# The three largest of fifteen router weights: eight largest and replacement in place of comparing all pairs

**Profile.** One profiled execution on the slowest core, in us unless ns is written; L12 is line 12 of the kernel. 1 busy time (PEld: TensorE's weight loads), 2 busy tenths in 40 slices (PEclk: granted clock), 3 DMA queues, 4 the chain that ended last, 5 costly groups with the idle time before them and its releaser, 6 DMA issues. The chain is left out here.

```text
span 2112.8 us, 43964 instructions
## 1 busy us (share of the span) xinstructions
PE 2004.0 (95%) x15930; PEld 791.9 (37%) x15930; DVE 1727.5 (82%) x3041; ACT 1382.8 (65%) x2573; POOL 1501.0 (71%) x712
## 2 busy tenths in 40 slices
PE   7899999999999999999999999999999999598998
PEld 4542333333333333333333333333333322376766
DVE  5857888888888888888888888889898985488886
ACT  2307777777777777777777777777777777344443
POOL 0207989989999989898989898989898989100000
PEclk7858999999999999999999999999999999799999
DMA  3303232323241323232323232332322210200000
GB/s 114 102 23 86 73 99 55 110 48 111 48 115 43 114 45 111 44 114 52 106 68 91 64 93 74 81 82 73 85 74 65 76 22 6 65 11 21 10 10 11
DMA packets 112372, 142.35 MB, mean 67 GB/s; under 512 B 19103, under 2 KB 89073, under 8 KB 112161
## 3 DMA queue, kind: packets, MB, share of 16 engines
q1 hardware_dynamic: 81242, 74.75, 15.3%
q10 hardware_dynamic: 30278, 62.73, 8.8%
q0 software_dynamic: 640, 2.10, 0.2%
HBM read 76.75 MB, written 6.29 MB: 39 GB/s over the span
## 5 line engine op out<-in xcount | busy, mean ns | idle before, releaser
L576 POOL TENSOR_TENSOR x_weights<-x_weights,x_gate_T 128x1024 f32<-128x1024 f32 x576 | 1350.8, 2372 | 245.4 <-ACT x_weights L755 242.9
L755 ACT ACTIVATE x_weights<-x_ps_s 128x512 f32<-128x512 f32 x1664 | 903.6, 596 | 405.9 <-PE x_ps_s L1066 396.0
L805 DVE TENSOR_REDUCE x_top<-x_ps_r 128x2 f32<-128x800 f32 (+1 forms) x1024 | 990.8, 989 | 208.7 <-PE x_ps_r L1050 190.3
L1083 PE MATMUL x_ps_o<-x_weights,x_values 128*32 128x512 f32 x6656 | 886.9, 605 | 7.7 <-ACT x_o_sb L671 3.3
L1050 PE MATMUL x_ps_r<-x_k_aug,x_q_aug 57*128 57x400 bf16 (+1 forms) x2048 | 351.3, 338 | 1.1 <-DVE x_top L805 0.9
L1066 PE MATMUL x_ps_s<-x_q_aug,x_k_aug 60*128 60x256 bf16 x3328 | 326.5, 274 | 18.4 <-ACT x_weights L755 6.8
L1066 PEld LDWEIGHTS x_ps_s<-x_q_aug,x_k_aug 60*128 60x128 bf16 x3328 | 102.5, 94 | 630.6 <-ACT x_weights L755 504.3
L1020 DVE TENSOR_TENSOR x_weights<-x_weights,x_ps_g 128x1024 f32<-128x1024 f32 x256 | 310.1, 1211 | 20.2 <-ACT x_weights L755 10.6
L1412 POOL DMA_DIRECT2D out_dram<-moe_res x8 | 6.2, 774 | 292.8 <-DVE moe_res L1633 292.8
L1083 PEld LDWEIGHTS x_ps_o<-x_weights,x_values 128*32 128x32 f32 x6656 | 133.5, 108 | 195.8 <-issue 121.8
L1487 ACT ACTIVATE moe_hT<-moe_ps_h,moe_b 128x512 f32<-128x512 f32 x128 | 87.7, 685 | 137.0 <-PE moe_ps_h L1420 137.0
(11 more groups left out here) (181 smaller groups left out, 1469.5 us busy)
## 6 DMA issues: line engine op xcount, KB each, us to landing
x_k_aug<-x_k_part SPq DMA_DIRECT2D x896, 52.0 KB
x_nat<-in_mask_BxSxS_ik_dram ACTq DMA_DIRECT2D x16, 1601.0 KB, 6.6
x_nat<-in_fside_BxSxS_dram ACTq DMA_DIRECT2D x16, 1601.0 KB, 7.6
x_ctx_nat<-in_ctx_dram SPq DMA_DIRECT2D x16, 768.0 KB
x_q_aug<-x_q_part SPq DMA_DIRECT2D x224, 32.0 KB
x_q_aug<-x_top_part SPq DMA_DIRECT2D x192, 2.0 KB
x_dram<-x_weights ACTq DMA_DIRECT2D x8, 256.0 KB, 3.1
x_x_q<-x_dram SPq DMA_DIRECT2D x16, 128.0 KB, 2.2
```

Of the source, the lines that this page charges most:

```text
L576: pool.tensor_tensor(w[:, :, 0:SQ], w[:, :, SQ:], gate_T[:, t, :].unsqueeze(1).to_broadcast([P, HG, SQ]), ALU.mult)\
L755: act.activation(w[:, 2 * e:2 * e + 2, SQ:], ps_s[e][:, :].rearrange("p (h q) -> p h q", h=2), ACT.Exp).then_inc(exp_ready, 1)
L805: dve.tensor_reduce(top4[:, :, :].rearrange("p (e i) h -> p e i h", e=2)[:, :, j * QT + qt, part], bank_pair(m)[:, :, 0:PART[part]], AX_X, ...
L1083: last = pe.matmul(ps_o[32 * j:32 * j + 32, :], values[u][:, t, (DH + 1) * h:(DH + 1) * h + 32], ring(u, g, t)[:, place, :], start=(t == 0 ...
```

**Starting point.**

| | before |
|---|---|
| time, median of 3 | 2113.82 us |
| the profiled execution, own time | 2114.41 us |
| its span | 2112.8 us |
| TensorE matmuls busy | 2004.0 us (95%) |
| VectorE busy | 1727.5 us (82%) |
| ScalarE busy | 1382.8 us (65%) |
| GpSimd busy | 1501.0 us (71%) |
| busy in 1896 to 1932 us (36 us of the expert pass) | TensorE 35.21, VectorE 31.11, ScalarE 15.14 us |
| busy in 1932 to 1970 us (38 us, begins with a return of the loop) | TensorE 33.38, VectorE 29.28, ScalarE 15.57 us |

**Reference program.**

```python
x = _layernorm(x + attn(x, ...))            # wavelet mixing
x = _layernorm(x + xattn(x, ctx, ...))      # cross attention, 16 heads
x = _layernorm(x + ffn(x, ...))             # the part that changes

def _L0_ffn_ref(x, router_W, router_b, sW1, sb1, sW2, sb2, eW1, eb1, eW2, eb2):
    E, K, T = 15, 3, 1.0
    ...
    xt = x.reshape(n, d)                                     # n = 4096 rows, d = 128
    shared = jax.nn.relu(xt @ sW1 + sb1) @ sW2 + sb2
    probs = jax.nn.softmax((xt @ router_W + router_b) / T, axis=-1)
    top_p, top_i = jax.lax.top_k(probs, K)
    cw = jnp.zeros((n, E)).at[jnp.arange(n)[:, None], top_i].set(top_p)
    h = jax.nn.relu(jnp.einsum('nd,edh->neh', xt, eW1) + eb1)
    ye = jnp.einsum('neh,ehd->ned', h, eW2) + eb2
    routed = jnp.einsum('ned,ne->nd', ye, cw)
    return (shared + routed).reshape(b, l, d)
```

**Modification.**

`weigh` no longer compares each of the 15 probabilities of a row with each other one to get its rank. It takes the eight largest of the row (`max`, one instruction per tile of 128 rows), overwrites the fourth to the eighth of them with -1, and has `match_replace` write a copy of the row in which one match of each of the eight values is 0. The row is 20 long: its last five elements hold -1 from the start and take the matches of the five overwritten values. The weights are the row minus that copy. The six stages after experts 10 to 14 and after the last accumulation become three, after experts 11, 12 and 13. GpSimd fills five elements per row in place of the triangular mask.

```diff
--- before.py
+++ after.py
@@ -1318,7 +1318,6 @@
 
     with Scope(nc, "moe") as s:
         ident = s.sb("ident", [P, P])
-        earlier = s.sb("earlier", [P, E, E])
         w1 = s.sb("w1", [P, JOBS, H])
         w2 = s.sb("w2", [P, JOBS, D])
         b1_rows = s.sb("b1_rows", [JOBS, H])
@@ -1350,10 +1349,9 @@
         expd = s.sb("expd", [P, TT, E])
         total = s.sb("total", [P, TT])
         inv_total = s.sb("inv_total", [P, TT])
-        prob = s.sb("prob", [P, TT, E])
-        above = s.sb("above", [P, TT, E, E])
-        tied = s.sb("tied", [P, TT, E, E])
-        rank = s.sb("rank", [P, TT, E])
+        prob = s.sb("prob", [P, TT, E + 8 - K])
+        others = s.sb("others", [P, TT, E + 8 - K])
+        best = s.sb("best", [P, TT, 8])
         ps_x = s.ps("ps_x", [P, CH])
         ps_r = s.ps("ps_r", [P, 512])
         ps_h = [s.ps(f"ps_h{u}", [P, CH]) for u in range(2)]
@@ -1376,7 +1374,7 @@
         o_ready = s.sem("o_ready")
         o_read = s.sem("o_read")
         var2_ready, std2_ready = s.sem("var2_ready"), s.sem("std2_ready")
-        above_ready, rank_ready = s.sem("above_ready"), s.sem("rank_ready")
+        rank_ready = s.sem("rank_ready")
         res_ready, res_free = s.sem("res_ready"), s.sem("res_free")
         stored = [s.sem(f"stored{u}") for u in range(2)]
         block = s.stack.enter_context(nc.Block())
@@ -1400,10 +1398,7 @@
         def _(pool):
             make_identity(pool, ident, zeroed, ident_made)
             pool.memset(eps[:, :], EPS).then_inc(set_up, 1)
-            pool.memset(earlier[:, :, :], 1.0).then_inc(set_up, 1)
-            pool.wait_ge(set_up, 2)
-            pool.affine_select(out=earlier[:, :, :], in_=earlier[:, :, :], compare_op=ALU.is_gt, fill=0.0,
-                               base=0, pattern=[[1, E], [-1, E]], channel_multiplier=0).then_inc(set_up, 1)
+            pool.memset(prob[:, :, E:], -1.0).then_inc(set_up, 1)
             pool.sem_inc(res_free, 2)
             with pool.Fori(0, chunks // 2) as i:
                 for u in range(2):
@@ -1542,7 +1537,7 @@
 
         @block.vector
         def _(dve):
-            PREP = 11
+            PREP = 10
 
             def over(ap, n):
 
@@ -1584,34 +1579,29 @@
 
             def weigh(c, u, base, stage):
 
-                other = prob[:, :, :].unsqueeze(2).to_broadcast([P, TT, E, E])
-                own = prob[:, :, :].unsqueeze(3).to_broadcast([P, TT, E, E])
                 if stage == 0:
                     dve.wait_ge(exp_ready, c + 1)
                     dve.tensor_reduce(total[:, :], expd[:, :, :], AX_X, ALU.add).then_inc(step, 1)
                     dve.wait_ge(step, base + 6)
                     dve.reciprocal(inv_total[:, :], total[:, :]).then_inc(step, 1)
                     dve.wait_ge(step, base + 7)
-                    dve.tensor_tensor(prob[:, :, :], expd[:, :, :], over(inv_total[:, :], E), ALU.mult).then_inc(step, 1)
+                    dve.tensor_tensor(prob[:, :, 0:E], expd[:, :, :], over(inv_total[:, :], E), ALU.mult).then_inc(step, 1)
                 if stage == 1:
                     dve.wait_ge(step, base + 8)
-                    dve.tensor_tensor(tied[:, :, :, :], other, own, ALU.is_equal).then_inc(step, 1)
+                    pass_wait(dve, passed)
+                    for t in range(TT):
+                        last = dve.max(best[:, t, :], prob[:, t, 0:E])
+                    last.then_inc(step, 1)
+                    dve.wait_ge(step, base + 9)
+                    dve.memset(best[:, :, K:], -1.0).then_inc(step, 1)
                 if stage == 2:
-                    dve.tensor_tensor(above[:, :, :, :], other, own, ALU.is_gt).then_inc(step, 1)
-                if stage == 3:
-                    dve.wait_ge(step, base + 9)
+                    dve.wait_ge(step, base + 10)
+                    pass_wait(dve, passed)
                     for t in range(TT):
-                        last = dve.tensor_tensor(tied[:, t, :, :], tied[:, t, :, :], earlier[:, :, :], ALU.mult)
-                    last.then_inc(step, 1)
-                if stage == 4:
-                    dve.wait_ge(step, base + 11)
-                    dve.tensor_tensor(above[:, :, :, :], above[:, :, :, :], tied[:, :, :, :], ALU.add).then_inc(above_ready, 1)
-                if stage == 5:
-                    dve.wait_ge(above_ready, c + 1)
-                    dve.tensor_reduce(rank[:, :, :], above[:, :, :, :], AX_X, ALU.add).then_inc(rank_ready, 1)
+                        last = dve.match_replace(others[:, t, :], best[:, t, :], prob[:, t, :], 0.0)
+                    last.then_inc(rank_ready, 1)
                     dve.wait_ge(rank_ready, c + 1)
-                    dve.scalar_tensor_tensor(out=cw[u][:, :, :], in0=rank[:, :, :], scalar=float(K), in1=prob[:, :, :],
-                                             op0=ALU.is_lt, op1=ALU.mult).then_inc(cw_ready, 1)
+                    dve.tensor_tensor(cw[u][:, :, :], prob[:, :, 0:E], others[:, :, 0:E], ALU.subtract).then_inc(cw_ready, 1)
 
             def variance_sum(c, u):
                 dve.wait_ge(o_read, c * JOBS + (JOBS + 2))
@@ -1658,24 +1648,22 @@
                         normalize(c + 1, 1 - u, ahead)
                     if prepare and e == 8:
                         shift(c + 1, ahead)
-                    if prepare and e >= 10:
-                        weigh(c + 1, 1 - u, ahead, e - 10)
+                    if prepare and 11 <= e < 14:
+                        weigh(c + 1, 1 - u, ahead, e - 11)
                 n = c * JOBS + E
                 dve.wait_ge(o_ready, n + 3)
                 dve.wait_ge(o_read, n + 2)
                 dve.tensor_tensor(acc[u][:, :, :], acc[u][:, :, :], ps_acc[:, :].rearrange("p (t d) -> p t d", t=TT),
                                   ALU.add).then_inc(o_read, 1)
-                if prepare:
-                    weigh(c + 1, 1 - u, ahead, 5)
 
             dve.sem_inc(yin_free, 2)
             dve.sem_inc(o_read, 2)
             variance(0, 0, 0)
             dve.wait_ge(small_loaded, 16 * len(small))
-            dve.wait_ge(set_up, 3)
+            dve.wait_ge(set_up, 2)
             normalize(0, 0, 0)
             shift(0, 0)
-            for stage in range(6):
+            for stage in range(3):
                 weigh(0, 0, 0, stage)
             chunk(0, 0, True, first=True)
             with dve.Fori(0, PAIRS) as i:
```

**Forecast.** The prediction took TensorE to bound the expert stage, so VectorE savings count only where TensorE waits: 1.7 us at the start plus 2 x 1.25 us at the loop's returns make 4.2 us, to 2109.6 us, range 2105 to 2114.

**Outcome.** Change in run time: -0.49%.

The changed kernel takes 2101.86 us (median of 6 runs, 2099.33 to 2106.07) where the kernel before took 2113.29 us in runs beside it (2109.55 to 2114.55). The ratio is 0.9951 with an interval of 0.9935 to 0.9966, that is 7 to 14 us less. The profiled execution took 2099.89 us (span 2098.2).

What follows compares the result with a forecast made beforehand.

Steps and rivals of the forecast that it cites:

- the standstill: At each of two returns of the loop, VectorE stands 2.98 us with nothing to issue; forecast to stay.
- TensorE is the bound of the expert pass: Expert stage: TensorE busy 35.21 of 36 us, VectorE 31.11; VectorE loses roughly 3.7 us per chunk, nearly all off the path.
- A search costs 0.16 to 0.22 us, the new ranking about 2.4 us: Ranking per chunk: eight searches make 1.3 to 1.8 us, with fill, final subtraction and waits about 2.4; 6.1 us go.
- The first chunk gains the 1.70 us: At the start, TensorE waits 1.70 us for the first accumulation; ranking 3.7 us earlier removes that wait whole.
- The two returns gain 1.25 us each by an earlier branch: Weights finished two experts before, so each of two loop returns begins 1.08 + 0.22 us sooner, about 1.25 us each.
- TensorE's wait of 3.26 us: At each return of the loop, TensorE waits 3.26 us while VectorE, after the last rank sum and weight, stands 2.98 us.
- Slower, at 2119 us, if a search cost 1 us: Ranking takes 8.4 us, first chunk ends about 2.5 us later, VectorE late to both returns; chance of slower 0.07.
- The sum of 4.2 us: Whole forecast gain on the path: 1.7 us at the start plus 2 x 1.25 us at the returns.

**Why the prediction was wrong.**

The prediction was 2109.6 us, with a range of 2105 to 2114; the changed kernel took 2101.86 us, 11.4 us less than the kernel before. The main cause of the measured gain is that the change moved the head (the first instruction) of VectorE's loop body by 14 instructions, past an edge between blocks of its code; the standstill of VectorE behind the branch at each of the two returns of the loop (2.83 and 1.50 us at the first, 2.72 and 1.49 us at the second) went with it. With the old ranking untouched and six empty instructions ahead of the loop (increments of a semaphore that nobody waits for), the kernel took 2104.87 us against 2113.83, 9 us of the gain without any of the change's work; with two, which leave the head ahead of the edge, it took 2114.54. With the new ranking and the head put back ahead of an edge by 242 empty instructions, the standstills were there again and the kernel took 2122.2 us; with eight more, past the edge, 2116.67.

Point by point:

- *TensorE is the bound of the expert pass, and work taken from VectorE gives next to nothing in a plain chunk.* Right. VectorE's busy time fell by 4.1 us per chunk (28.93 to 24.81; 3.7 were forecast), and a plain chunk took 33.1 us where it had taken 33.2 to 33.3.
- *A search costs 0.16 to 0.22 us, the new ranking about 2.4 us.* Right in kind, a little too dear: 0.16 and 0.17 us with 0.09 us for the load of the values, and 1.64 us from the first search to the weights in the first chunk, where the old ranking took 5.83.
- *The first chunk gains the 1.70 us that TensorE waits for its weights.* Right: that wait is gone, and the first chunk is 1.6 us shorter.
- *The two returns gain 1.25 us each by an earlier branch, and the standstill itself stays.* This is the step that failed, in its second half. The first half holds and was sized a little small: with the new ranking and the standstill put back, the chunk at a return took 35.90 us against 37.70 before, 1.8 us less, at a granted clock of 1.00 in both. From the start of the last accumulation to the branch it is 0.09 us with the new ranking (2013.95 to 2014.04) and was 1.80 (1931.05 to 1932.85), because VectorE's sequencer, which runs the branch, no longer waits for the accumulation and the rank to end. The second half is wrong: without the standstill that chunk takes 33.1 or 33.2 us, another 2.7 us less. In the profiled executions the two returns gave 4.5 and 3.1 us, not 2.5 together. The prediction also saw only part of what the standstill cost. It named the 2.98 us ahead of the first multiply-add and TensorE's wait of 3.26 us, but not the second idle time of 1.50 us; and VectorE, once late, made TensorE wait twice more in the same chunk (0.34 and 1.01 us), 4.6 us in all, about the 4.5 us that this chunk was longer than its neighbour. With the old ranking the place is worth more (9 us) than with the new (5.5 us), whose earlier branch already hides a part of the standstill, so the two effects are not added. The standstill was read as a fixed price of the loop's return, though it was a price of where the code lay, and the change altered that too.
- *Slower, at 2119 us, if a search cost 1 us.* No: it costs a sixth of that (0.16 or 0.17 us).

The sum of 4.2 us was a fair account of the ranking alone, a little small: 1.6 us in the first chunk and 1.8 us at each return make 5.2. The run with the new ranking, the standstill and 242 empty instructions agrees: it took 2122.2 us, and less the 12.7 us by which these delayed the expert pass (an estimate from one profile) that is about 2109.5, 5.5 us below the kernel before beside it (2115.02). That it meets the 2109.6 us of the prediction to 0.1 us is luck. The rest of the way to 2101.86 is the place of the code. Shown is that the place decides on the standstill, by five positions of the head (4 and 2 instructions ahead of an edge, 2, 4 and 10 behind one). Not shown in the same way is how the 14.6 us between the two profiled executions split: that is read from these two alone, and 4.4 us of it lie in the first 295 us, whose code the change leaves as it was.

**What to carry to other kernels.**

An idle time marked "issue" right behind a loop's branch, repeated a few instructions later inside a group that waits for nothing, was code being brought in this kernel. Where it is seen again, try a few empty instructions ahead of the loop before any work on its content. Here the edge was found from the trace, by the place of the second idle time; counting instructions told only how far an edit moves the head. And a change that adds or takes instructions ahead of a loop is two changes; to price the one that was meant, compare it at the same place of the loop's head. Only heads up to 4 instructions ahead of an edge and up to 10 behind one were run; what a body costs that begins further ahead of an edge is not known. A gain that comes from the place alone is as easily lost with the next edit.

**What the runs showed of the hardware that was not expected.**

A return of the loop whose body begins two to four instructions ahead of an edge between code blocks cost VectorE 2.7 to 3.0 us behind the branch and 1.3 to 2.4 us more at the edge; one that begins two to ten instructions behind it cost nothing that can be seen, with a body of 306 instructions and with one of 320. The queue that brings instructions shows it as well, and needs no timeline:

```
kernel                                    head against the edge   packets of the instruction queue, MB
before                                    4 ahead                 84, 0.68
old ranking, 2 instructions added         2 ahead                 84, 0.68
old ranking, 6 added                      2 behind                73, 0.60
changed                                   10 behind               73, 0.60
changed, 242 added                        4 ahead                 85, 0.70
changed, 250 added                        4 behind                75, 0.61
```

Ten or eleven packets, 0.08 or 0.09 MB, come and go with the standstill. By the Trainium skill, Runtime: NRT & Kernel Launch, section "Instruction fetch mechanics", blocks hold 256 instructions and crossing into the next one in sequence is mostly hidden; the first agrees with the trace, since the change's 14 instructions and 242 empty ones, 256 together, put the edge behind the same two multiply-adds as before (a block size that divides 256 would do so too). Counting alone would not have found the edge, though: by the count it comes at instruction 2755 of the program as built, which is no multiple of 256. The second does not hold right behind a branch, where the crossing cost 1.50 and 1.49 us in the kernel before.

An empty increment of a semaphore on VectorE is not free: 121 in a row filled 14.70 us, and 11.41 us at the second place, at most 0.12 and 0.09 us each; 125 in their place filled 15.06 and 11.79 us, about 0.1 us for each one more.

TensorE's clock differed between chunks of the same work: 33.3 us at a granted 1.00 and 34.7 at 0.95 in one execution of the old ranking with six instructions added. In the latter a pair of first products at the chunk's head shows 2.07 us where others show 1.02, the duration at 1.2 instead of 2.4 GHz, and TensorE had been busy 34.20 of the 34.60 us ahead of that. The 0.95 is a mean: 0.50 was granted from 1933.30 to 1935.40 us and 1.00 from 1937 us on. Which chunk is hit differs from execution to execution of programs whose TensorE code is the same, so a comparison of single chunks needs the granted clock beside it.
